# Ten gathered neighbours instead of eight for one row tile in four, and a maximum in one strided operation

### Which function is being tuned?

```python
x = x + gnn(adj, layernorm(x))          # 8 graphs, 1024 nodes, 128 features
x = x + ffn(layernorm(x))

def gnn(A, X):
    idx = the first 25 columns with A != 0 of each row (fewer if there are fewer)
    agg = X[idx].max(axis=2)                       # over the neighbours
    agg = where(degree <= 25, maximum(agg, 0), agg)
    return relu(concatenate([X, agg]) @ W + b)

def ffn(x):                                        # 16 experts, 2 per token
    top_probs, top_idx = top_k(softmax(x @ gate_w + gate_b), 2)
    top_probs = top_probs / sum(top_probs)
    return sum over the two: top_probs * (silu(x @ w1[e]) * (x @ w2[e])) @ w3[e]
```

### Which lines change?

For the last row tile of each chunk (`XT`) ten neighbours are gathered instead of eight; the slot loop's first two slots (`s < XG`) therefore do only the other three row tiles, 384 of 512 columns. The membership marks are 0.5 instead of 1; the scan adds each mark and the one before it, so that the running count is a half number only at a member, and the multiplication with the membership goes. The scan's second operand is a copy of the marks in PSUM, written by ScalarE (from SBUF for chunk 0). ScalarE has five one-hot slots instead of six. The maximum over the eight gathered rows is one `tensor_reduce` with a strided view, followed by the two extra rows for the last tile and the floor by itself. In the expert tiles the last scatter and the filling stores come earlier, and more of the stores are ScalarE's. At the end the shares and a wait for all expert rows come before the two last ordinary combines.

```diff
+    XG = 2
+    XT = CT - 1
+    SHORT = CH - P
-    ACT_SLOTS = (1, 4, 7, 10, 13, 16)
+    ACT_SLOTS = (1, 5, 8, 11, 14)
-    COUNT_AT, FIND_AT, ROWS_AT = (0, 2, 5, 10), (1, 3, 7, 11), 12
-    REDUCED, FIRST_REDUCED = (4, 9, 12, 15), (8, 11, 13, 16)
+    COUNT_AT, MARKS_AT, FIND_AT, ROWS_AT = (0, 2, 5, 8), (0, 3, 6, 9), (2, 4, 7, 10), 11
+    REDUCED, FIRST_REDUCED = (4, 9, 13, 16), (8, 11, 13, 16)
-    FILL_ACT = range(NE - 4, NE)
+    FILL_SP, FILL_ACT = range(10), range(10, NE)
...
+        def drawn(i):
+            return SG + XG if i == XT else SG
+        def columns(s):
+            return SHORT if s < XG else CH
+        def blocks_of(v, s):
+            return v.rearrange("p (j c) -> p j c", c=CH)[:, :, 0:columns(s)]
...
-        TURN_AT, LOGITP_AT, LOGITD_AT, PICK_AT, RANKP_AT, RANKD_AT, SEND_AT, MAP_AT = 6, 7, 8, (9, 10), 12, 12, 12, 14
+        TURN_AT, LOGITP_AT, LOGITD_AT, PICK_AT, RANKP_AT, RANKD_AT, SEND_AT, MAP_AT = 6, 7, 8, (8, 9), 11, 11, 11, 14
+        FILLING = UN + SEND_AT
...
                 if j == SAFE:
-                    for e in range(NE):
-                        if e not in FILL_ACT:
-                            fill_up(sp, e)
                     sp.wait_ge(s_filled, NE * 16)
...
+                if j == FILLING:
+                    for e in FILL_SP:
+                        fill_up(sp, e)
...
+                for c in range(drawn(i) - SG):
+                    pool.indirect_dma_start(
+                        out=near_x[:, c, :], out_offset=None, in_=feat[:, :],
+                        in_offset=bass.IndirectOffsetOnAxis(ap=nb_row[:, h, CT, c:c + 1].bitcast(u32), axis=0))\
                         .then_inc(s_near[i], 16)
...
-                    act.activation(onehot[:, ring(h, s), part], rank_t[h][:, part], ACT.Abs,
-                                   bias=slot_bias[:, s:s + 1]).then_inc(s_dist, 1)
+                    act.activation(blocks_of(onehot[:, ring(h, s), part], s), blocks_of(rank_t[h][:, part], s), ACT.Abs,
+                                   bias=slot_bias[:, s:s + 1], scale=2.0).then_inc(s_dist, 1)
...
+            def copy_marks(k, i):
+                act.wait_ge(s_member, CT * k + i + 1)
+                act.wait_ge(s_running, CT * k + i)
+                act.activation(marks_ps[:, :], marks[:, i % 2, 2:N + 2], ACT.Copy).then_inc(s_copied, 1)
...
-                dve.tensor_scalar(member[:, i, :], adj_in[:, i, :], 0.0, None, ALU.not_equal).then_inc(s_member, 1)
+                dve.tensor_scalar(marks[:, i % 2, 2:N + 2], adj_in[:, i, :], 0.0, 0.5, ALU.not_equal, ALU.mult).then_inc(s_member, 1)
...
-                dve.tensor_tensor_scan(running[:, i, :], member[:, i, :], nought.broadcast_to([P, N]), 0.0, ALU.add, ALU.max)\
+                dve.tensor_tensor_scan(running[:, i, :], marks[:, i % 2, 1:N + 1],
+                                       marks[:, i % 2, 2:N + 2] if first else marks_ps[:, :], 0.0, ALU.add, ALU.add)\
                     .then_inc(s_running, 1)
-            def rank_members(k, i):
-                dve.wait_ge(s_running, CT * k + i + 1)
-                dve.tensor_tensor(member[:, i, :], member[:, i, :], running[:, i, :], ALU.mult).then_inc(s_ranked, 1)
...
-                last = dve.max_index(found[:, i, :], wanted[:, :], member[:, i, :])
-                if i == CT - 1:
+                last = dve.max_index(found[:, i, :], wanted[:, :], running[:, i, :])
+                if i == XT:
+                    last = dve.max_index(found[:, CT, :], wanted_x[:, :], running[:, i, :])
                     last.then_inc(s_top, 1)
...
-                dve.tensor_tensor(halves[:, :, :], near[:, i, 0:4, :], near[:, i, 4:8, :], ALU.max).then_inc(s_half, 1)
-                dve.tensor_tensor(halves[:, 0:2, :], halves[:, 0:2, :], halves[:, 2:4, :], ALU.max).then_inc(s_half, 1)
-                dve.scalar_tensor_tensor(out=near_max[:, i, :], in0=halves[:, 0, :], scalar=floor[:, h, i:i + 1],
-                                         in1=halves[:, 1, :], op0=ALU.max, op1=ALU.max).then_inc(s_red, 1)
+                dve.tensor_reduce(near_max[:, i, :], near[:, i, :, :].rearrange("p s c -> p c s"), AX.X, ALU.max).then_inc(s_half, 1)
+                if i == XT:
+                    for c in range(XG):
+                        dve.wait_ge(s_half, (CT + XG) * k + XT + 1 + c)
+                        dve.tensor_tensor(near_max[:, i, :], near_max[:, i, :], near_x[:, c, :], ALU.max).then_inc(s_half, 1)
+                dve.tensor_scalar(near_max[:, i, :], near_max[:, i, :], floor[:, h, i:i + 1], None, ALU.max).then_inc(s_red, 1)
...
+                have = SHORT if s <= XG else CH
+                if s == XG:
+                    dve.tensor_copy(agg[:, h, SHORT:CH], bank[ring(h, s)][:, SHORT:CH])
+                dve.tensor_tensor(agg[:, h, 0:have], bank[ring(h, s)][:, 0:have], agg[:, h, 0:have], ALU.max).then_inc(s_max, 1)
...
+            shares(TILES - NB, TILES, 1)
+            for u in range(UN):
+                dve.wait_ge(s_yst[u], 16 * (B + 1))
             for q in range(QUADS - 4, QUADS - 2):
                 combine(q, 0)
                 combine(q, 1)
-            shares(TILES - NB, TILES, 1)
...
-                        last = pe.matmul(bank[r][:, :], xparts[:, h, j, part_, :], onehot[:, r, j * CH:(j + 1) * CH],
+                        last = pe.matmul(bank[r][:, 0:columns(s)], xparts[:, h, j, part_, :], onehot[:, r, j * CH:j * CH + columns(s)],
                                          start=(j == 0 and part_ == 0), stop=(j == NB - 1 and part_ == 1))
```

More of the change, by code:

```diff
@@ L57, in build @@
     assert SCALE * np.sqrt(C - 1) < 65504 and HALVES == 2 and SG == 8
-    assert len(ACT_SLOTS) * 2 < S and CT == 4 and ACT_SLOTS[0] < AHEAD < ACT_SLOTS[1]
+    assert XG < S and len(ACT_SLOTS) * 2 < S and CT == 4 and ACT_SLOTS[0] < AHEAD < ACT_SLOTS[1]
     BIG = 3.0e38
@@ L99, in build @@
         shared = sb("shared", [P, 4, NB * CH], f16)
-        member = shared[:, 0, :].rearrange("p (t n) -> p t n", t=CT)
-        running = shared[:, 1, :].rearrange("p (t n) -> p t n", t=CT)
-        rank_t = (shared[:, 2, :], sb("rank_t", [P, NB * CH], f16)[:, :])
+        running = shared[:, 0, :].rearrange("p (t n) -> p t n", t=CT)
+        rank_t = (shared[:, 1, :], sb("rank_t", [P, NB * CH], f16)[:, :])
+        marks = shared[:, 2:4, :].rearrange("p r f -> p (r f)")[:, 0:2 * (N + 2)].rearrange("p (r n) -> p r n", r=2)
         wanted = sb("wanted", [P, SG], f16)
-        found = sb("found", [P, CT, SG], u32)
-        valid = sb("valid", [P, CT, SG], f32)
+        wanted_x = sb("wanted_x", [P, SG], f16)
+        found = sb("found", [P, CT + 1, SG], u32)
+        valid = sb("valid", [P, CT + 1, SG], f32)
         floor = sb("floor", [P, 2, CT], f32)
-        nb_row = sb("nb_row", [P, 2, CT, SG], i32)
+        nb_row = sb("nb_row", [P, 2, CT + 1, SG], i32)
         feat_end = sb("feat_end", [P, 1], f32)
         near = sb("near", [P, CT, SG, C], f32)
-        halves = sb("halves", [P, SG // 2, C], f32)
+        near_x = sb("near_x", [P, XG, C], f32)
         near_max = sb("near_max", [P, CT, C], f32)
@@ L214, in build @@
         bank = [ctx.enter_context(nc.psum_tensor(f"slot{i}", [P, CH], f32)) for i in range(NRING)]
-        rk_ps = [ctx.enter_context(nc.psum_tensor(f"rk_ps{i}", [P, CH], f32)) for i in range(2)]
+        marks_ps = ctx.enter_context(nc.psum_tensor("marks_ps", [P, N], f32))
+        rk_ps = [marks_ps[:, i * CH:(i + 1) * CH] for i in range(2)]
         fin_ps = ctx.enter_context(nc.psum_tensor("fin_ps", [P, CH], f32))
         y_ps = rk_ps
-        nought = rk_ps[0][:, 0:1]
         s_w = sem("weights_loaded")
@@ L228, in build @@
         s_member = sem("member_done")
+        s_copied = sem("marks_copied")
         s_running = sem("running_count_done")
-        s_ranked = sem("ranks_done")
-        s_nought = sem("nought_ready")
+        s_wanted = sem("wanted_ranks_ready")
         s_top = sem("top_chain")
@@ L236, in build @@
         s_near = [sem(f"gathered{i}") for i in range(CT)]
-        s_half = sem("near_halving_chain")
+        s_half = sem("near_max_chain")
         s_red = sem("near_max_done")
@@ L330, in gathered @@
         def gathered(b, h):
-            return SG * (2 * b + h + 1)
+            return 2 * b + h + 1
+        def drawn(i):
[4 more added lines that the diff above has]
+            return v.rearrange("p (j c) -> p j c", c=CH)[:, :, 0:columns(s)]
         QUADS = TILES // QT
@@ L339, in build @@
         NEAR_AT, MERGED_AT, PRODUCT_AT, X1_AT, STATS_AT, VAR_AT, RSTD_AT, APPLY_AT = 0, 0, 1, 1, 2, 3, 4, 4
-        TURN_AT, LOGITP_AT, LOGITD_AT, PICK_AT, RANKP_AT, RANKD_AT, SEND_AT, MAP_AT = 6, 7, 8, (9, 10), 12, 12, 12, 14
-        N_CONST = 17
+        TURN_AT, LOGITP_AT, LOGITD_AT, PICK_AT, RANKP_AT, RANKD_AT, SEND_AT, MAP_AT = 6, 7, 8, (8, 9), 11, 11, 11, 14
+        FILLING = UN + SEND_AT
+        N_CONST = 18
         LAST = (B - 1) * NB
@@ L368, in build @@
         LN2_VAR, LN2 = 3, 5
-        HALF = 2
         RC_A, RC_B = 11, 6
```

(91 more changed lines are left out.)

### Where does the old version spend its time?

One profiled execution on the slowest core, in us unless ns is written; L12 is line 12 of the kernel. 1 busy time (PEld: TensorE's weight loads), 2 busy tenths in 40 slices (PEclk: granted clock), 3 DMA queues, 4 the chain that ended last, 5 costly groups with the idle time before them and its releaser, 6 DMA issues.

```text
span 1298.0 us, 24421 instructions
## 1 busy us (share of the span) xinstructions
PE 1231.6 (95%) x6928; PEld 708.4 (55%) x6928; DVE 1088.6 (84%) x2096; ACT 956.3 (74%) x1028; POOL 899.9 (69%) x806
## 2 busy tenths in 40 slices
PE   1999999999999999999999999999999987899994
PEld 0444444445444544445444544444445477899994
DVE  7989898989898989898989898889888766457876
ACT  2797978798869886987789688968897654455553
POOL 1777566776787578767876778577768667566665
PEclk9999999999999999999999999999999999899997
DMA  8635333444344424433433343334243423335754
GB/s 231 144 85 128 84 100 82 124 107 95 90 109 111 110 72 120 118 94 80 135 95 91 94 124 93 91 94 122 61 119 115 122 73 89 90 94 174 202 166 147
DMA packets 172995, 145.12 MB, mean 112 GB/s; under 512 B 85218, under 2 KB 151140, under 8 KB 172900
## 3 DMA queue, kind: packets, MB, share of 16 engines
q1 hardware_dynamic: 137984, 87.67, 26.3%
q0 software_dynamic: 25088, 51.50, 14.0%
q10 hardware_dynamic: 9828, 4.94, 1.4%
HBM read 97.80 MB, written 29.44 MB: 98 GB/s over the span
## 4 chain that ended last, share of the span: by engine, by line
PE 58%; DVE 17%; issue 13%; ACT 4%; POOL 3%; DMA 2%; DVEq 1%; SPq 1%; POOLq 0%; ACTq 0%
PE slot L1289 41%; PE slot L1388 9%; DVE onehot L877 5%; PE rk_ps L1397 4%; DVE agg L887 3%; ACT onehot L624 2%; POOL dispatched L563 2%; DVE shared L779 1%; ACT xs L638 1%; POOL near L552 1%; DVE shared L791 1%; PE slot L1372 1%; DVE stats L841 1%; DVE shared L786 1%; PE fin_ps L1312 1%
## 5 line engine op out<-in xcount | busy, mean ns | idle before, releaser
L1289 PE MATMUL slot<-onehot,xparts 128*128 128x512 f16 x4352 | 956.2, 380 | 29.7 <-DVE onehot L877 27.7
L552 POOL DMA_INDIRECT near<-feat,nb_row x512 | 595.4, 1163 | 260.2 <-issue 155.6
L1289 PEld LDWEIGHTS slot<-onehot,xparts 128*128 128x128 f16 x4352 | 425.0, 98 | 528.4 <-issue 36.7
L624 ACT ACTIVATE onehot<-onehot,one 128x2048 f16<-128x2048 f16 x190 | 368.8, 1989 | 0.0
L616 ACT ACTIVATE onehot<-rank_t,slot_bias 128x2048 f16<-128x2048 f16 x96 | 186.7, 1992 | 94.3 <-PE slot L1289 94.3
L887 DVE TENSOR_TENSOR agg<-slot,agg 128x512 f32<-128x512 f32 x256 | 174.7, 682 | 61.0 <-PE slot L1289 56.6
L616 ACT ACTIVATE onehot<-shared,slot_bias 128x2048 f16<-128x2048 f16 x94 | 182.6, 1991 | 49.6 <-PE slot L1289 41.0
L600 POOL DMA_INDIRECT pair_rows<-onehot x144 | 146.9, 1020 | 76.0 <-issue 58.0
L563 POOL DMA_INDIRECT dispatched<-pay,pos_i x128 | 152.7, 1193 | 49.5 <-issue 38.1
L1388 PE MATMUL slot<-onehot,xs 128*128 128x128 f32 x1152 | 156.7, 279 | 6.7 <-DVE xs L1101 5.8
L786 DVE TENSOR_TENSOR_SCAN shared<-shared,rk_ps 128x1024 f16<-128x1024 f16 x64 | 146.3, 2287 | 2.2
(11 more groups left out here) (151 smaller groups left out, 792.0 us busy)
## 6 DMA issues: line engine op xcount, KB each, us to landing
adj_in<-in_adj SPq DMA_DIRECT2D x64, 512.0 KB, 4.3
onehot<-dispatched SPq DMA_DIRECT2D x144, 64.5 KB, 2.1
near<-feat,nb_row POOLq DMA_INDIRECT x512, 2.6
near<-pair_rows SPq DMA_DIRECT2D x14, 512.0 KB, 4.3
xin<-in_x SPq DMA_DIRECT2D x8, 512.0 KB
feat<-xs SPq DMA_DIRECT2D x8, 512.0 KB, 4.1
shared<-in_L_ffn_w SPq DMA_DIRECT2D x2, 2048.0 KB
out<-onehot ACTq DMA_DIRECT2D x14, 256.0 KB, 2.6
```

The lines of the kernel that those rows point to most:

```text
L552: pool.indirect_dma_start(out=near[:, i, c, :], out_offset=None, in_=feat[:, :], in_offset=bass.IndirectOffsetOnAxis(ap=nb_row[:, h, i, c: ...
L624: last = act.activation(part, part, ACT.Relu, bias=one[:, 0:1], scale=-1.0)
L1289: last = pe.matmul(bank[r][:, :], xparts[:, h, j, part_, :], onehot[:, r, j * CH:(j + 1) * CH], start=(j == 0 and part_ == 0), stop=(j == ...
```

### What were the times without the change?

| | before |
|---|---|
| time, median of 3 (us) | 1300.32 (1298.69 to 1300.98) |
| profiled execution: time / span (us) | 1299.81 / 1298.0 |
| TensorE busy | 1231.6 us (95%) |
| VectorE busy | 1088.6 us (84%) |
| ScalarE busy | 956.3 us (74%) |
| GpSimd busy | 899.9 us (69%) |
| DMA, mean | 112 GB/s |

### What happened to the run time?

New time over old: 0.9970, so close to no change.

The kernel takes 1296.85 us after the change and 1300.59 us before it (median of seven runs each): ratio 0.9970, 95% interval 0.9958 to 0.9981. That is 3.7 us, where 32 were forecast; the time lies above the range.

A forecast was written before the change was run, and what follows sets the result against it. The prediction took TensorE to set the slot loop's pace, with GpSimd tight. From 1300.3 us it subtracted 19 (loop), 2 (start) and 10 (expert tiles), giving 1269 us; it predicted 1268 us, range 1256 to 1284.

The forecast's parts named there:

- The one-pass maximum should cost about what the three steps did: Slot loop, VectorE: the single reduction over gathered rows was expected to take about as long as the old three-step maximum.
- stays near its old load: Slot loop: VectorE was expected to keep about its old load, 124.82 us busy in the 140 us from 530 us on.
- its other gains and losses: VectorE per chunk: one more search (1.22 us), one-hot and two small maxima, against four multiplications spared (0.68 us each).
- TensorE sets the pace, and 512 products that lose 128 columns free 28 us, of which the loop gains 19: Slot loop: 512 products save about 0.055 us each, 28 us on TensorE; with 9 us lost to GpSimd, 19 remain.
- GpSimd is the tight engine and costs 9 us: Slot loop: 25 x 1.47 = 37 us more gathers bring GpSimd to about 791 us, TensorE needing 778; 9 us lost.
- The strided reduction holds up GpSimd (the way to 1345 us): Slot loop, slower case: gathers cost 1.62 instead of 1.47 us, GpSimd needs 855 us for 800, kernel near 1345 us.
- The start gets 2 us shorter without the multiplications: Before the slot loop: the start loses three or four multiplications on its chain, about 2 us.
- Ten us from the earlier filling stores: Expert tiles: filling stores go out five tiles earlier, removing TensorE's 10.7 us wait for rows held behind them; 10 us gained.
- The two last ordinary combines, now behind a wait for all expert rows, about cancel: Kernel end: the later combine was expected to about cancel, with no term in the sum.

### Why was the prediction wrong?

The main cause of the outcome is the strided reduction on VectorE. It reads eight values 512 bytes apart and takes 1.916 us for 1024 elements; with the floor as a step of its own a row tile costs 2.24 us where the three old steps cost 1.46. By these means that is 50 us more work on an engine that had 124.82 us busy of 140; over the whole slot loop VectorE's busy time rose from 901.1 to 945.0 us. VectorE took TensorE's place as the engine that sets the loop's pace (131.55 of 140, TensorE down from 139.47 to 136.21). With the three steps put back and all else as changed, VectorE worked 900.4 us in the loop and the kernel took 1272.24 us instead of 1296.85.

- *"The one-pass maximum should cost about what the three steps did", and so VectorE "stays near its old load".* This is the step that failed. The reduction got no price from any row, and its stride was left out of the sum: over eight neighbouring elements the same reduction takes 1.204 us and the kernel 1274.08 us, and then the sentence would have held. The floor as its own step adds about 0.3 us more, which no term had. The rest of what was said of VectorE was right: its other gains and losses cancel, as the 900.4 us with the three steps show. The Trainium skill says of it, in "Advanced Engine Details and Errata", section "Memory Cachelines", that accesses to SBUF that each touch another 16-byte line are slower and that the tolerated stride depends on the type. These traces agree, with 1.916 against 1.204 us; the Trainium skill gives no factor there, and here it is 1.6. Only these two strides were run, so that the lines are the reason isn't shown.
- *TensorE sets the pace, and 512 products that lose 128 columns free 28 us, of which the loop gains 19.* Right while VectorE keeps up: with the three steps TensorE's busy time in the loop fell by 25.7 us (1007.9 to 982.2), and the loop took 991.4 us, 19.9 less than the 1011.3 of before. In the changed kernel the freed time only became idle time of TensorE (29.4 us of the loop, 3.6 before), and the loop took 1015.8 us.
- *GpSimd is the tight engine and costs 9 us.* The count was right, 789 of 800 us in use, but the conclusion wasn't. Leaving the two gathers per chunk out gave 1300.62 us with the strided reduction and 1272.51 us with the three steps, so neither kernel waited for them. Even with the three steps the loop fell 8 us short of 28, but not because of these gathers. The traces show where: 2.3 us is the busy time that TensorE saved less than 28, and 5.8 us is idle time that it gained (9.4 us instead of 3.6), in waits for tiles that ScalarE writes (`xs_t` 3.0 us, `pay` 3.0, one-hots 1.6) and VectorE (`sel` 1.8). Why these come late wasn't tried apart. So it is partly luck that 19 us for the loop would have come out.
- *The strided reduction holds up GpSimd (the way to 1345 us).* It doesn't: a gather took 1.139 us with it, 1.135 with the three steps and 1.161 in the kernel before (without its issue).
- *The start gets 2 us shorter without the multiplications.* It got 2.1 shorter: the first slot product starts at 25.6 instead of 27.7 us.
- *Ten us from the earlier filling stores.* TensorE's wait of 10.7 us for rows behind these stores is gone, but the expert tiles became only 6.9 us shorter. The stretch now opens with a wait of 3.1 us for VectorE, and 10.7 - 3.1 = 7.6 us is near what was gained. Behind either wait groups of eight products take 1.91 us where most take 1.06. No run tries these parts one by one.
- *The two last ordinary combines, now behind a wait for all expert rows, about cancel.* From the last tile's product to the end of the span there are 21.0 us instead of 19.0. In the trace these combines now stand in the chain, from 1281.4 to 1285.7 us, between the landing of the last expert rows and the last load; in the kernel before that load started 0.1 us after the rows had landed. No run has the old order alone.

The sum of the four parts (start, loop, expert tiles, end) is -2.1 + 4.5 - 6.9 + 2.0 = -2.5 us in the profiled executions, and -3.7 us between the medians. With the three steps, at 1272.24 us, the forecast of 1268 us would have been 4 us off.

### What carries over to other kernels?

Price a fused operation by how it walks through memory, not by its elements: one pass over a strided view can cost more than a tree of three dense passes that read three quarters more elements (1792 against 1024 here). When a change takes work from the engine that sets the pace, add up the next engine's new load first; a small rise there turns the gain into idle time. And a chain of waits that runs through a full engine shows that it is busy, not that it is the limit: take some of its work away and see. With the three steps the chain ran to 59% through GpSimd's gathers, and 32 gathers fewer moved the time by 0.3 us.

### What did the runs show of the hardware that was not expected?

VectorE's maximum over eight f32 values per output, 128 partitions x 1024 elements, took 1.204 us with the values side by side and 1.916 us with them 512 bytes apart. The half-number trick cost the scan nothing (its price is ScalarE's copy of the marks, 1.0 us a row tile): the scan took 2.277 us with a second operand of 1024 f32 values in PSUM, and 2.287 us before with one PSUM value repeated. One-hots over eight blocks of 384 columns instead of 512 took 0.950 us for 3072 elements against 1.236 for 4096, so the gaps between the blocks cost nothing that shows.

TensorE's granted clock fell after some of its pauses. In the changed kernel the 3.13 us of waiting at the loop's end are followed by a stretch at 0.50, 1.2 of 2.4 GHz, in which eight products took 1.91 us instead of 1.06. The stretches before, in and after the wait (start:end and length in us, busy us of TensorE, of its weight loads, VectorE, ScalarE and GpSimd, then TensorE's clock, DMA share and GB/s):

```profile
1030.00:1041.00 11.00, 10.73 (x57) 4.80 (x56) 8.59 (x22) 0.00 (x0) 4.08 (x6) 1.00 0.51 131
1042.00:1045.00 3.00, 0.03 (x1) 0.00 (x0) 1.02 (x4) 0.40 (x2) 0.00 (x0) 0.89 0.25 61
1046.00:1050.00 4.00, 4.00 (x21) 4.00 (x20) 1.92 (x5) 2.49 (x5) 2.21 (x3) 0.50 0.13 33
```

So removing the 10.7 us stall of the filling stores also removed its echo (in the kernel before, 0.50 from 1109 to 1113 us), and the new, shorter wait brought one of its own. Not every pause did so: in the kernel before with the strided reduction put in, six waits of 1.57 to 1.70 us came in the loop, one every second chunk, and the clock fell after four of them.
